# A graph-attention kernel: the eighth fold of a stream step moved from behind the attention's sums to in front of them

## The edit

The fold of the eighth quarter of pair g + 1 is issued on TensorE directly after the seventh, and `sum_rows` comes after both. `spans` stays last. No other engine's program is altered.

```diff
                 if folding:
                     fold(g + 1, 6)
+                if folding:
+                    fold(g + 1, 7)
                 if steady or a >= 0:
                     sum_rows(0, a)
-                if folding:
-                    fold(g + 1, 7)
                 spans(g - 1)
```

## The computation

```python
h = jnp.maximum(_layernorm(x, axis=-1), 0.0)
x = x + _L0_gnn_ref(h, adj, weight, weight_a1, weight_a2)
h = jnp.maximum(_layernorm(x, axis=-1), 0.0)
x = x + _L1_gnn_ref(h, adj, W, a)

# _L0_gnn_ref; _L1_gnn_ref is the same with four heads of 32 columns
h = xx @ weight
e = leaky_relu(h @ weight_a1 + (h @ weight_a2).T, 0.2)
attention = softmax(where(adj_hat > 0, e, -inf), axis=-1)
return attention @ h
```

## The kernel as it stood

| | before |
|---|---|
| time, median of 3 (lowest, highest) | 1170.92 us (1167.36, 1172.54) |
| profiled execution | 1171.61 us, span 1169.9 us |
| TensorE matmuls, busy | 843.3 us (72%) |
| VectorE, busy | 710.0 us (61%) |
| GpSimd, busy | 654.5 us (56%) |
| ScalarE, busy | 594.3 us (51%) |
| mean granted clock of TensorE | 0.783 of full speed |
| HBM read and written | 316.02 MB and 12.85 MB |

### Profiler output for the unedited kernel

The page is one execution under the profiler, slowest core; times in us unless marked ns, Lnnn a source line. Parts: engine busy times, 40 slices in busy tenths (PEclk is TensorE's granted clock), DMA queues, the critical chain, the costliest instruction groups (busy, mean ns, idle before and its releaser), DMA issues.

```text
span 1169.9 us, 17677 instructions
## 1 busy us (share of the span) xinstructions
PE 843.3 (72%) x4416; PEld 617.0 (53%) x4416; DVE 710.0 (61%) x3439; ACT 594.3 (51%) x1747; POOL 654.5 (56%) x663
## 2 busy tenths in 40 slices
PE   0866788777877877777878777776345377788886
PEld 0542245455554554454545555455345377778876
DVE  7123645765666477757675677766623866666664
ACT  2861346667667666766667656765433122112220
POOL 1000344335434447575547777777776777777772
PEclk9986669888888888888787787876576588776787
DMA  8799999999999999999999999991122233333331
GB/s 291 280 315 404 413 395 398 401 394 402 394 395 405 379 391 401 399 389 389 389 403 385 389 379 383 401 349 43 41 45 58 47 73 72 72 72 72 72 71 35
DMA packets 86432, 324.21 MB, mean 277 GB/s; under 512 B 16862, under 2 KB 41793, under 8 KB 53568
## 3 DMA queue, kind: packets, MB, share of 16 engines
q1 hardware_dynamic: 49328, 277.65, 60.3%
q0 software_dynamic: 20544, 37.49, 12.4%
q10 hardware_dynamic: 16464, 7.98, 2.6%
HBM read 316.02 MB, written 12.85 MB: 281 GB/s over the span
## 4 chain that ended last, share of the span: by engine, by line
PE 24%; DMA 22%; POOL 19%; ACT 12%; issue 12%; DVE 9%; DVEq 0%; ACTq 0%; POOLq 0%; SPq 0%
DMA ring<-adj 20%; PE ps_code L1028 9%; POOL shared L571 8%; POOL ring L571 7%; PE ps_sum L971 3%; PE ps_sum L976 3%; ACT shared L724 2%; POOL shared L538 2%; PE ps_h L931 1%; ACT turned_dist L780 1%; PE ps_h L995 1%; ACT code_sb L687 1%; PE ps_sum L967 1%; ACT shared L661 1%; PE ps_sum L973 1%
## 5 line engine op out<-in xcount | busy, mean ns | idle before, releaser
L538 POOL DMA_INDIRECT shared<-table,idx_all x320 | 320.8, 1003 | 385.3 <-DVE idx_all L1697 293.6
L1028 PE MATMUL ps_code<-ring,fold_w 128*128 128x512 fp8e5 x1024 | 341.1, 464 | 101.0 <-DMA ring<-adj 100.6
L1028 PEld LDWEIGHTS ps_code<-ring,fold_w 128*128 128x128 fp8e5 x1024 | 103.5, 114 | 240.0 <-issue 194.8
L1642 DVE COPY keys<-ps_h 128x2 f32<-128x2 f32 x32 | 5.1, 160 | 203.4 <-PE ps_h L987 203.4
L557 POOL DMA_INDIRECT early_buf<-table,idx_all x96 | 107.1, 1115 | 32.4 <-issue 28.3
L571 POOL DMA_INDIRECT shared<-table,idx_all x100 | 99.7, 997 | 34.6 <-issue 34.6
L571 POOL DMA_INDIRECT ring<-table,idx_all x88 | 85.5, 972 | 26.8 <-issue 26.8
L701 ACT ACTIVATE pick<-shared 128x1024 f32<-128x1024 uint8 x64 | 67.1, 1049 | 59.9 <-PE ps_sum L976 59.9
L687 ACT ACTIVATE code_sb<-ps_code 128x512 f32<-128x512 f32 x64 | 38.1, 595 | 115.8 <-PE ps_code L1028 115.7
L976 PE MATMUL ps_sum<-shared,pick 128*128 128x128 f32 x392 | 77.1, 331 | 26.1 <-ACT shared L734 26.1
L971 PE MATMUL ps_sum<-shared,ident 128*128 128x128 f32 x448 | 85.5, 333 | 11.7 <-DVE own L1378 11.7
(11 more groups left out here) (219 smaller groups left out, 1977.2 us busy)
## 6 DMA issues: line engine op xcount, KB each, us to landing
ring<-adj SPq DMA_DIRECT2D x256, 1024.0 KB, 9.2
shared<-table,idx_all POOLq DMA_INDIRECT x420, 2.7
table<-tab ACTq DMA_DIRECT2D x16, 264.0 KB, 17.8
out<-x_sb SPq DMA_DIRECT2D x32, 128.0 KB, 2.0
table<-tab ACTq DMA_DIRECT2D x27, 132.0 KB, 10.0
ring<-table,idx_all POOLq DMA_INDIRECT x124, 2.6
early_buf<-table,idx_all POOLq DMA_INDIRECT x96
table<-tab SPq DMA_DIRECT2D x5, 132.0 KB, 2.2
```

Of the source, the lines that this page charges most:

```text
L538: nc.gpsimd.indirect_dma_start(to, None, tables[0][0:N, :], bass.IndirectOffsetOnAxis(ap=idx_all[:, 2 * m + s, k:k + 1], axis=0), bounds_c ...
L1028: done = nc.tensor.matmul(ps_code[:, s, :], fold_w[:, fold, :], ring8[:, slot, k, :, 0], start=(fold == 0), stop=(fold == FOLDS - 1))
```

## Timing with the edit

New time over old: 1.0024, so close to no change.

The changed kernel took 1172.01 us in the median of 20 runs (1166.92 to 1174.03), the kernel before 1169.01 us in the median of 20 runs beside them (1163.97 to 1172.54). The ratio is 1.0024 with a 95% interval of 1.0013 to 1.0035: slower by 2.8 us or 0.24% by the ratio (3.0 us between the two medians), which is small but clear of zero.

A forecast was written before the change was run, and what follows sets the result against it. The DMA engines were taken to bound stream steps 4 to 30, so earlier and later freed slots came to about zero and each step kept its length. The forecast was 1171 us, no change, range 1164 to 1179 us.

The forecast's parts named there:

- the DMA engines bound it: Stream steps 4 to 30: DMA busy share 1.01 and 1.00, so each step of some 23.7 us should keep its length.
- the eighth fold would start about 2.7 us earlier: In a stream step: its quarter should land near 498.8, while the old order began the fold at 501.53.
- the sums' wait for ScalarE: TensorE in the step shown: a wait of 1.40 us, which the earlier eighth fold would fill.
- the spans about 1 us later: End of a step: sums end near 503.4 instead of 501.6, so spans and next pair's first folds come about 1 us later.
- The sums were put at 3.7 us: TensorE in a step: the sums take some 3.7 us without their wait for ScalarE.
- How many loads were in flight: Stream: two or more loads stay in flight either way, so the DMA engines should stay busy.
- one slot freed early against three freed late: Ring slots in a step: one freed 2.7 us early against three freed 1 us late, about zero.
- The rival: Later spans push VectorE's pick_map and the third fold; 0.4 us in each of 27 steps, 1182 us; slower by over 0.5%: 0.17.
- The time after the stream: After the stream's last step: may move by a microsecond or two, with no direction given.

## Looking back

### Why the prediction was right, and where it was off by a little

**What bounds the stream.** It was said that the DMA engines bound it, and that the new order therefore leaves each step its length. This held. Their busy share was 1.00 to 1.01 at 387 to 395 GB/s before and after in the stretches shown, and a step took 23.65 and 23.66 us. With the new order in steps 4 to 29 alone the kernel took 1169.38 us where the kernel before took 1169.67 (ratio 1.000, interval 0.9982 to 1.0019). This is the main cause of the outcome, that moving 3 to 4 us of TensorE's work in each of 27 steps moved 1170 us by only a quarter of a per cent.

**What moves inside a step.** It was said that the eighth fold would start about 2.7 us earlier, fill the sums' wait for ScalarE, and put the spans about 1 us later. The fold came 2.67 us behind the seventh instead of 5.69, 3.0 us earlier. The wait for ScalarE in front of the last products of the sums, 17.9 us from 300 to 780 us before, is gone from the trace of the changed kernel. The price was sized a little low. The sums were put at 3.7 us; they took 4.14 us in the step shown, where TensorE stood idle 1.61 us for the landing ahead of them and did their first part at a granted clock of 0.50, and 4.0 to 4.4 us in the mean of steps 4 to 29 in the three traces with the new order there. So the spans came 1.2 to 1.8 us later behind the seventh fold (8.14, 8.27 and 8.72 us instead of 6.91), not 1 us. The waits for the spans and for pick_map grew by 0.6 and 0.3 us a step, and with the steps as long as before this shift was slack and stayed in the step. How many loads were in flight, and the sum of one slot freed early against three freed late, was not measured by itself; the unchanged DMA share and step length are what shows that they came to nothing.

**How much slack there is.** The rival was that the later spans hold up VectorE's pick_map and with it the third fold, at 1182 us. A loss by later spans is real, but begins later than this change reaches. With the sums and the spans held back by one more landing in steps 4 to 29 the kernel took 1205.61 us (ratio 1.0323): the DMA share fell to 0.97, a step took 24.8 us instead of 23.6, and TensorE's wait for pick_map grew from 26.3 to 34.7 us in 480 us. In the step followed there the chain went on from VectorE over ScalarE's `h_sb` and TensorE's `turn`, the work for layer 1's table, and not over pick_map itself, so the rival had the cause right and at most a part of the path.

**The end of the stream, the step that was mis-sized.** The prediction let the time after the stream "move by a microsecond or two" and counted it as zero. It has a sign. In the old order the sums of step 30, the last step with folds, are done in the time in which the last load lands; in the new one TensorE idles for the landing, 0.86 us in the trace, and does them behind it. From the seventh fold to the spans it took 7.50 and 7.63 us in the two traces with the old order there, and 8.16 to 9.47 us in four with the new one, 1.2 us more in the mean; 1.0 us of it is still there when GpSimd gets to the gathers of the last pair's neighbours. No load is left behind which that could hide. With idle products put in front of step 30's sums, which brought the spans 4.80 us later, the kernel took 3.3 us more (1174.24 against 1170.98 us). So step 30 is the one where the change costs time, and measured with the new order there alone the medians were 0.8 and 1.0 us above before, with intervals that hold zero (0.998 to 1.0024 and 0.9989 to 1.0034).

**What stays open.** The whole change measures 2.8 us (1.0024, and 1.0023 when it was run once more), and 1.0 to 1.2 us are shown in the traces. The rest can't be placed. The kernel with the new order everywhere but in step 30 is 3.0 us faster than the whole change, which points to step 30 again; the kernel with the new order in step 30 alone, run twice, says 1 us. The intervals of these kernels are some 2 us wide to either side. Of the kernels with the same order up to step 30, single executions reached its seventh fold at 785.57 to 791.14 us, and the part behind the start of the last pair's gathers took between 336.8 and 341.3 us in the traces, longest with the whole change; the order in the stream might have a share in that, and no run settles it. There is a sign of it: GpSimd stood idle 3.03, 1.83 and 3.09 us for the table behind step 30 in three traces with the old order in the stream, and 0.55, 0.66 and 0.30 us in three with the new one, so it came there with its gathers later. TensorE's clock is not the cause as far as the runs go: its mean over the runs was 0.772 for the changed kernel and 0.771 in its repetition, and 0.770 for the kernel before beside that. Within the 20 runs of the changed kernel slower ones had somewhat lower clocks (1166.92 us at 0.789, 1173.78 us at 0.764), but in the 12 of the kernel with the old order in step 30 this didn't show (1171.67 us at 0.781).

### What to carry to other kernels

Where loads set the pace, moving small work in front of or behind a load's landing is free as long as it stays within the slack, and the slack has an edge that the DMA share shows: it was 1.00 for the change, and 0.97 for the kernel that lost 36 us. Look apart at the last step of such a stream. Here the work put behind the last landing came 1.2 us later in the traces, with nothing left to hide it, while the same work ahead of it was done in the time of the transfer; so an order that costs nothing in the loop can cost something in its last turn.

### What was not expected of the hardware

The loss past the slack came steeply. With the spans 1.2 us later in the step the kernel lost under 0.1 us a step (2.2 us in 26 steps at the upper end of the interval); held back by one landing more (2.9 us in the step shown), 4.8 us later in the mean, it lost 1.2 us a step in the trace and 1.4 by the medians.

The stream ran at 384 to 397 GB/s over stretches of 100 us between 300 and 700 us, gathers and stores included, with the DMA share at 1.00 to 1.01, in the traces of before, of both runs of the change and of the kernel with the old order in step 30 alone. The Trainium skill, "DMA: Bandwidth & Descriptors", in Where 436 GB/s comes from, puts the limit of one core on the side of the HBM at about 358 GB/s, as half of what its stack gives two cores, and that of the fabric at 435, and holds the first for what binds loads. With this one core at work the traces show more than the first and less than the second, and the measurement decides.
